# A gated-attention and mixture-of-experts layer on one core: a third set of inner row buffers, another order of GpSimd's gathers, and later weight loads

## The chip, the cores and the metric

The kernel runs on one core of a Trainium2 chip, in float32. The metric is the device time of one execution in microseconds (us). The kernel before was timed in three runs.

## The reference, cut to what matters

4096 tokens of width 256 pass through a gated attention block and then through a feed-forward block of "mixture of experts" form. Only the second block is touched. Each of its three linear layers (gate, up, down) has eight experts and its own router. Every token goes to the two experts with the highest logits, and the two products are added with softmax weights:

```
def _moe_linear(x, router_w, expert_w):       # x [T,din], router_w [E,din], expert_w [E,dout,din]
    logits = x @ router_w.T
    vals, idx = jax.lax.top_k(logits, 2)
    probs = jax.nn.softmax(vals, axis=-1)
    ...
g = _moe_linear(xt, router_gate, w_gate)      # 256 -> 1024
u = _moe_linear(xt, router_up, w_up)          # 256 -> 1024
inter = jax.nn.silu(g) * u
d = _moe_linear(inter, router_down, w_down)   # 1024 -> 256
```

## The kernel before, in words

**Slots and products.** The tokens of each linear layer are sorted by expert into slots of 128 rows (71 slots a layer). One slot is one product. The order of all 213 products g is fixed: gate slots 0 to 38 (g 0 to 38), up slots 0 to 38 (g 39 to 77), the other gate slots (g 78 to 109), the other up slots (g 110 to 141), and the down slots (g 142 to 212, `DOWN.base` is 142). TensorE turns the rows of slot g+1 (L1204) and then multiplies slot g with its expert's weights (L1230). ScalarE (L914) and VectorE (L1774) copy a half each of a gate or up product out of PSUM, and ScalarE stores it to the table `sorted_d` in HBM (L925, 512 KB, three slots `y_s`).

**Tiles.** An inner tile t is 128 tokens in their own order, 32 in all. For it the kernel gathers four blocks of 128 rows of 1024 (512 KB each): two gate products and two up products of each token, by indirect DMAs that GpSimd issues (L715 in `gather_products`; `c_got` counts the landings). ScalarE scales the first row of each pair (L933, or L935 and L936), VectorE adds the second (L1782, L1785), ScalarE takes the silu (L938), VectorE multiplies (L1795, which signals `c_done` of the tile). ScalarE stores the tile to `inter_d` (L952), TensorE turns it in the middle of a product (L1241) and multiplies it with the down router (L1248). The first 16 tiles are done at the products of `INNER_A`, two in five products from g = 85 to 122, and the other 16 at down slots 2 to 17 (`INNER_DOWN`, one at each product).

**Even tiles.** For even tiles the gate half is made earlier: `gather_gate_early(n)` fetches the two gate blocks of tile 2n (L702) and ScalarE and VectorE make silu(g) of them at the products in `EARLY_H` (L943, L1800, L948), in place of x, which waits in HBM. So at its own product an even tile needs two gathers and an odd one four. GpSimd issues early gathers three products ahead, in the loop that also gathers the rows of product g+7.

**Buffers.** `in4[0]` and `in4[1]` hold four blocks each, for even and for odd tiles, so that the gathers of tile t+2 wait for `c_done` of tile t. An even tile uses only the blocks 2 and 3 of `in4[0]`.

**GpSimd in the down stage.** At down slot s it runs, in this order: the gather of the rows of slot s+4 (L681), the scatter of the result of slot s-1 (L721, which waits for ScalarE's copy L908), and the gathers of tile t+2, which wait for `c_done` of tile t (t = 14+s).

**Weights.** SyncE loads expert weights of 1 MB one after another (L530 and L492), each after the products that use the old ones.

## Time and profile before

| what | before |
|---|---|
| median of three runs | 1349.93 us (1347.79 to 1350.66) |
| the profiled execution's own time | 1346.25 us |
| its span, first to last instruction | 1344.5 us |
| mean granted TensorE clock | 0.979 of full speed |
| matrix multiplications (PE) busy | 93% of the span |
| VectorE, ScalarE, GpSimd busy | 44%, 34%, 33% |
| DMA | 331.66 MB, 247 GB/s over the span |

The span is what the rows speak of. The profiled execution took 1.75 us more than its span and 3.7 us less than the median of the runs. PE is TensorE's matmul, PEld its weight load, DVE VectorE, ACT ScalarE, POOL GpSimd, SP SyncE; a q behind a name is the engine's sequencer. A matmul's end is modelled, so that a busy PE can hide short waits; waits are better read from the starts of the groups.

### The profile page before, as it was taken

The numbers are of one execution on the slowest core, as the hardware profiler recorded it, in microseconds if no ns is written. First come the engines' busy times: TensorE is split into PE (matmuls) and PEld (weight loads), VectorE is DVE, ScalarE is ACT, GpSimd is POOL, SyncE is SP. The second block draws the span as 40 slices with busy tenths as digits, with TensorE's granted clock in tenths as the row PEclk, the third lists the DMA queues.
The fourth block names the chain that finished last, engine by engine and source line by source line (L and its number), as shares of the span: only waits on it lengthen the run. The fifth ranks groups of instructions, "written<-read, shape, count | busy, mean of one in ns | idle before, by whom it ended". The sixth has DMA issues, their size and how long they took to land.

```text
span 1344.5 us, 18701 instructions
## 1 busy us (share of the span) xinstructions
PE 1250.9 (93%) x5412; PEld 817.1 (61%) x5412; DVE 595.7 (44%) x1549; ACT 462.5 (34%) x819; POOL 447.9 (33%) x451
## 2 busy tenths in 40 slices
PE   4999999997999999999999998999788899999992
PEld 2445548886544444444455554545777798888882
DVE  6455333558456472222244444472355562112323
ACT  2343331332322223333244544533344432222322
POOL 3000010112322223342434445331666525444430
PEclk9999999999999999999999999999889899999997
DMA  6222264451995459865899999897988865485545
GB/s 209 107 94 94 94 271 167 160 200 38 328 358 192 169 198 384 321 242 209 306 393 420 410 352 415 332 338 267 322 302 314 302 263 176 155 280 163 183 141 199
DMA packets 95602, 331.66 MB, mean 247 GB/s; under 512 B 13824, under 2 KB 27008, under 8 KB 86048
## 3 DMA queue, kind: packets, MB, share of 16 engines
q0 software_dynamic: 38880, 132.28, 28.7%
q1 hardware_dynamic: 25664, 101.41, 20.2%
q10 hardware_dynamic: 30976, 96.90, 18.2%
q8 instruction: 49, 0.80, 0.2%
q14 instruction: 33, 0.27, 0.1%
HBM read 200.65 MB, written 129.89 MB: 246 GB/s over the span
## 4 chain that ended last, share of the span: by engine, by line
PE 76%; DMA 10%; DVE 6%; POOL 3%; ACT 2%; issue 2%; ACTq 0%; DVEq 0%; POOLq 0%; SPq 0%
PE bank L1230 45%; DMA arena<-sorted,pos_up 6%; PE bank L1204 6%; PE bank L1050 4%; PE bank L1044 4%; PE bank L1116 3%; DMA sorted<-arena 3%; PE bank L1248 2%; PE bank L1105 2%; PE bank L1102 2%; PE bank L1072 2%; POOL arena L715 2%; PE bank L1241 2%; PE bank L1038 1%; PE bank L1025 1%
## 5 line engine op out<-in xcount | busy, mean ns | idle before, releaser
L1230 PE MATMUL bank<-arena 128*128 x2272 | 784.5, 492 | 6.9 <-ACT arena L893 4.5
L1230 PEld LDWEIGHTS bank<-arena 128*128 128x128 f32 x2272 | 419.4, 193 | 232.8 <-issue 206.6
L1774 DVE COPY arena<-bank 128x512 f32<-128x512 f32 x142 | 98.0, 690 | 279.7 <-PE bank L1230 201.7
L687 POOL DMA_INDIRECT arena<-x_d,ids x142 | 137.7, 970 | 238.4 <-PE bank L1204 177.5
L914 ACT ACTIVATE arena<-bank 128x512 f32<-128x512 f32 x142 | 84.6, 596 | 319.3 <-PE bank L1230 250.8
L1204 PEld LDWEIGHTS bank<-ident,arena 128*128 128x128 f32 x852 | 105.1, 145 | 63.6 <-issue 56.5
L1204 PE MATMUL bank<-ident,arena 128*128 128x128 f32 x852 | 130.2, 276 | 6.4 <-DMA arena<-x_d,ids 5.3
L721 POOL DMA_INDIRECT y_d<-arena,slots x71 | 76.0, 1070 | 140.7 <-ACT arena L908 136.1
L893 ACT ACTIVATE arena<-bank 128x256 f32<-128x256 f32 (+1 forms) x213 | 96.4, 452 | 72.0 <-PE bank L1204 70.5
L1857 DVE COPY arena<-bank 128x512 f32<-128x512 f32 x65 | 44.8, 691 | 146.8 <-PE bank L1204 146.1
L681 POOL DMA_INDIRECT arena<-inter_d,ids x71 | 69.1, 973 | 60.6 <-DVE slots L1725 27.7
L715 POOL DMA_INDIRECT arena<-sorted,pos_up x64 | 65.3, 1021 | 65.1 <-DVE arena L1795 24.7
L908 ACT ACTIVATE arena<-bank 128x256 f32<-128x256 f32 x71 | 27.1, 382 | 150.3 <-PE bank L1230 144.3
L1248 PEld LDWEIGHTS bank<-rd_sb,arena 128*128 128x128 f32 x512 | 62.8, 193 | 8.9 <-ACT arena L957 4.3
L1241 PE MATMUL bank<-ident,arena 128*128 128x128 f32 x256 | 37.8, 296 | 32.0 <-DVE lg L1806 17.2
L1241 PEld LDWEIGHTS bank<-ident,arena 128*128 128x128 f32 x256 | 31.5, 152 | 47.0 <-DVE arena L1795 43.0
L1248 PE MATMUL bank<-rd_sb,arena 128*128 128x8 f32 x512 | 59.4, 252 | 0.0
L1785 DVE SCALAR_TENSOR_TENSOR arena<-arena,comb_up 128x1024 f32<-128x1024 f32 x32 | 41.0, 1281 | 41.1 <-ACT arena L933 41.1
L1116 PE MATMUL bank<-arena 128*128 128x256 f32 x256 | 57.4, 382 | 1.6 <-DVE arena L1458 1.6
L1050 PE MATMUL bank<-arena 128*128 128x512 f32 x128 | 56.5, 593 | 1.8 <-DVE arena L1415 1.8
L657 POOL TENSOR_SCALAR arena<-arena,gamma_col,beta_col 128x512 f32<-128x512 f32 x8 | 10.2, 1280 | 143.1 <-ACT arena L821 143.1
L1044 PE MATMUL bank<-arena 128*128 128x512 f32 x128 | 57.1, 599 | 0.0
(231 smaller groups left out, 1209.2 us busy)
## 6 DMA issues: line engine op xcount, KB each, us to landing
sorted<-arena ACTq DMA_DIRECT2D x142, 512.0 KB, 6.1
arena<-in_w_gate SPq DMA_DIRECT2D x16, 1024.0 KB, 7.7
arena<-in_w_up SPq DMA_DIRECT2D x16, 1024.0 KB, 8.7
inter_d<-arena ACTq DMA_DIRECT2D x32, 512.0 KB, 6.4
gate_d<-arena SPq DMA_DIRECT2D x8, 1024.0 KB, 3.9
v_d<-arena SPq DMA_DIRECT2D x8, 1024.0 KB, 3.9
arena<-gate_d SPq DMA_DIRECT2D x8, 1024.0 KB, 4.9
arena<-v_d SPq DMA_DIRECT2D x8, 1024.0 KB, 6.8
```

The costliest lines, as they stand in the source:

```text
L687: pool.indirect_dma_start(rows_in[b], None, x2_d[0:known, :], indexed(ids[r][:, s:s + 1]))\
L715: pool.indirect_dma_start(in4[t % 2][k], None, sorted_d[r][0:known, :], indexed(at)).then_inc(c_got[t % 2].sem, 16)
L893: ins = act.activation(rows_t[g % 2][:, 0:w], bank[2 * (g % 2)][:, 0:w], ACT.Copy)
L914: ins = act.activation(y[:, 0:512], bank[4 + 2 * (g % 2)][:, :], ACT.Copy)
L1044: ins = pe.matmul(bank[3 + c % 2][:, :], wh_sb[:, k, HID + c * P:HID + (c + 1) * P], nt_s[b][:, k, :], start=(k == 0), stop=(k == KD - 1))
L1050: ins = pe.matmul(bank[5 + s % 2][:, :], nt_s[b][:, k, s * P:(s + 1) * P], wh_sb[:, k, 0:HID], start=(k == 0), stop=(k == KD - 1))
L1116: ins = pe.matmul(bank[4 + h][:, (s % 2) * D:(s % 2 + 1) * D], gated[c][:, s * P:(s + 1) * P], wo_sb[:, c, :], start=(c == 0), stop=(c == ...
L1204: ins = pe.transpose(bank[2 * (g % 2) + k // 4][:, (k % 4) * P:(k % 4 + 1) * P], rows[:, k * P:(k + 1) * P], ident[:, :])
L1230: ins = pe.matmul(bank[4 + 2 * (g % 2) + h][:, 0:w], rows_t[g % 2][:, k * P:(k + 1) * P], w_sb_all[:, ds(slab * SLAB + (k * width + h * w) ...
L1241: ins = pe.transpose(bank[first + 2 * (k // 4)][:, (k % 4) * P:(k % 4 + 1) * P], inter[t % 2][:, k * P:(k + 1) * P], ident[:, :])
L1248: ins = pe.matmul(bank[first][:, 0:E], inter_t[:, k * P:(k + 1) * P], rd_sb[:, k, :], start=(k == 0), stop=(k == KI - 1))
L1774: dve.tensor_copy(y_s[g % Y_SLOTS][:, 512:1024], bank[5 + 2 * (g % 2)][:, :])\
```

## The change

It has six parts.

1. Up rows of inner tiles get three sets of buffers (`up_of`): the two halves of `in4[0]` for even tiles by turns, and the upper half of `in4[1]` for odd ones. The gate rows of odd tiles stay in the lower half of `in4[1]`. Even tiles are fetched four tiles ahead (`next_in_set`), odd ones two ahead as before.
2. At product 79 GpSimd gathers the tiles 0, 1 and 2 (eight gathers in place of six). At the down stage's start the gathers of tile 18 are added.
3. In the down stage the gathers of the next inner tile come first at each slot, before the rows of slot s+4 and the scatter.
4. The first eight early gate rows are at the products 51, 54, ... 72, before at 44, 48, ... 72. The second early block always lies in `ring`, and GpSimd waits for the last early tile before it uses `ring` for down rows.
5. Four loads of gate weights wait until product 55 is done (before they followed the up weights at once).
6. The last down weights (expert 7) wait for the landing of tile 16's gathers; before they waited for product 141. The last up weights are issued outside of the loop, by a wait for the same count as before.

```
-EARLY_H = {44 + 4 * n: n for n in range(HELD_H)}
+EARLY_H = {51 + 3 * n: n for n in range(HELD_H)}
...
+def inner_set(t):
+    return t // 2 % 2 if early(t) else 2
...
 def got_inner(t):
-    return sum(16 * (2 if early(k) else 4) for k in range(t % 2, t + 1, 2))
+    return 32 * (t // 4 + 1) if early(t) else 64 * (t // 2 + 1)
...
+def next_in_set(t):
+    return t + 4 if early(t) else t + 2
...
+        up_of = [in4[0][2:4], in4[0][0:2], in4[1][2:4]]
...
+            sp.wait_ge(y_mm.sem, AT[UP, SURE] - 8)
             for e in range(HELD):
                 load_slab(e, e, w_gate)
...
             load_as_freed(3, w_up, GATE)
+            sp.wait_ge(y_mm.sem, AT[UP, FIRST])
+            load_expert(E - 1, w_up)
+            expert_landed(3 * E + E - 1)
             sp.wait_ge(routed.sem, UP_B.n + 1)
             load_as_freed(4, w_down, UP)
+            sp.wait_ge(c_got[inner_set(HT)].sem, got_inner(HT))
+            load_expert(E - 1, w_down)
+            expert_landed(4 * E + E - 1)
...
                 if early(t):
-                    ks = [k for k in ks if k >= 2]
-                if t >= 2 and (ks[0] == 0 or early(t)):
+                    ks = range(2, 4)
+                    if t >= 4:
+                        pool.wait_ge(c_done.sem, t - 4 + 1)
+                elif t >= 2 and ks[0] == 0:
                     pool.wait_ge(c_done.sem, t - 2 + 1)
...
-                    for t in range(2):
+                    for t in range(3):
                         gather_products(t)
-                if g in INNER_A and INNER_A[g] + 2 < HT:
-                    gather_products(INNER_A[g] + 2)
+                if g in INNER_A and next_in_set(INNER_A[g]) < HT:
+                    gather_products(next_in_set(INNER_A[g]))
...
+            pool.wait_ge(h_g.sem, 2 * HELD_H)
...
             gather_products(HT + 1, range(2, 4))
+            gather_products(HT + 2)
             for s in range(1, NT):
+                if s in INNER_DOWN and next_in_set(INNER_DOWN[s]) < T:
+                    gather_products(next_in_set(INNER_DOWN[s]))
...
                     gather_rows(DOWN.base + s + AHEAD_DOWN)
                 if s >= 1:
                     scatter_rows(s - 1)
-                if s in INNER_DOWN and INNER_DOWN[s] + 2 < T:
-                    gather_products(INNER_DOWN[s] + 2)
```

## Rows read from the trace of the kernel before

**Rows 1.** The page, part 4: the chain that ended last, by line.
```profile
PE bank L1230 45%; DMA arena<-sorted,pos_up 6%; PE bank L1204 6%; PE bank L1050 4%; PE bank L1044 4%; PE bank L1116 3%; DMA sorted<-arena 3%; PE bank L1248 2%; PE bank L1105 2%; PE bank L1102 2%; PE bank L1072 2%; POOL arena L715 2%; PE bank L1241 2%; PE bank L1038 1%; PE bank L1025 1%
```

**Rows 2.** The timeline of PE at products 47 and 48 (start us, duration us).
```profile
522.13 3.60 PE L1230 MATMUL bank<-arena 128*128 x8
...
528.95 5.37 PE L1230 MATMUL bank<-arena 128*128 x8 [2.99 <-ACT arena L893]
```

**Rows 3.** The chain, 500 to 530 us (start us, us, what).
```profile
507.49 8.46 DMA sorted<-arena
...
516.12 9.07 DMA sorted<-arena
```

**Rows 4.** The timeline of POOL, the first early gather.
```profile
501.58 0.94 POOL L702 DMA_INDIRECT x_sb<-sorted,pos_gate  x1 [8.19 <-issue]
```

**Rows 5.** Windows: busy us by engine, PEclk, DMA share, GB/s.
```profile
656.00:792.00 136.00, 135.52 (x555) 77.26 (x553) 61.63 (x118) 60.38 (x102) 57.26 (x61) 1.00 1.02 406
...
944.00:1088.00 144.00, 119.82 (x757) 108.59 (x756) 72.03 (x147) 65.10 (x97) 87.48 (x81) 0.92 0.87 309
```

**Rows 6.** The timeline of POOL: the ninth early gather.
```profile
796.19 0.94 POOL L702 DMA_INDIRECT x_sb<-sorted,pos_gate  x1 [13.81 <-issue]
```

**Rows 7.** The chain, 780 to 840 us: tile 13's fourth gather.
```profile
807.41 16.93 DMA arena<-sorted,pos_up
```

**Rows 8.** The timeline of PE: tile 12 turned, in product 115.
```profile
816.82 1.97 PE L1241 MATMUL bank<-ident,arena 128*128 128x128 f32 x8 [5.53 <-DVE arena L1795]
```

**Rows 9.** The chain, 930 to 960 us.
```profile
932.98 6.97 DMA sorted<-arena
...
942.03 5.42 DMA arena<-sorted,pos_up
```

**Rows 10.** The timeline of SP, 925 to 1000 us.
```profile
932.35 0.35 SPq L492 DMA_DIRECT2D arena<-in_w_down  x1
```

**Rows 11.** Line L925, stores issued from 612 to 646 us.
```profile
DMA to landing us min/median/max: 2.7/2.7/2.8
```

**Rows 12.** Line L1795, 957 to 1083 us: `c_done` of odd tiles 17 to 31.
```profile
L1795 DVE TENSOR_TENSOR arena<-arena x8: 1224/1224/1225, 957.9 to 1082.0; 128x1024 f32<-128x1024 f32 x8
```

**Rows 13.** The timeline of DVE: tile 19's last step, tile 20's first.
```profile
976.06 1.22 DVE L1795 TENSOR_TENSOR arena<-arena 128x1024 f32<-128x1024 f32 x1
...
980.76 1.28 DVE L1785 SCALAR_TENSOR_TENSOR arena<-arena,comb_up 128x1024 f32<-128x1024 f32 x1 [1.59 <-ACT arena L933]
```

**Rows 14.** The timeline of POOL between tiles 19 and 21.
```profile
976.47 1.68 POOL L721 DMA_INDIRECT y_d<-arena,slots  x1 [4.21 <-ACT arena L908]
978.46 0.96 POOL L715 DMA_INDIRECT arena<-sorted,pos_gate  x1 [0.31 <-issue]
...
980.97 1.88 POOL L715 DMA_INDIRECT arena<-sorted,pos_up  x1 [0.30 <-issue]
```

**Rows 15.** The chain: fourth gathers of tiles 19 and 21.
```profile
964.08 8.26 DMA arena<-sorted,pos_up
...
983.16 7.08 DMA arena<-sorted,pos_up
```

**Rows 16.** Line L715, 960 to 1072 us (tiles 19 to 31).
```profile
DMA to landing us min/median/max: 4.5/5.3/8.9
```

**Rows 17.** Line L715, tile 31's fourth gather.
```profile
L715 POOL DMA_INDIRECT arena<-sorted,pos_up x1: 1520/1520/1520, 1071.2 to 1071.2; - x1
...
DMA to landing us min/median/max: 6.5/6.5/6.5
```

**Rows 18.** The timeline of PE: two turns, one product apart.
```profile
981.84 1.07 PE L1204 MATMUL bank<-ident,arena 128*128 128x128 f32 x8
...
988.78 1.07 PE L1204 MATMUL bank<-ident,arena 128*128 128x128 f32 x8
```

**Rows 19.** Line L681, the whole span: gathers of down rows.
```profile
DMA to landing us min/median/max: 4.1/4.7/15.4
```

**Rows 20.** Line L681, 940 to 1075 us.
```profile
DMA to landing us min/median/max: 6.1/7.1/8.9
```

More of the change, by code:

```diff
@@ L362, in block_kernel @@
         h_of = [x_flat[:, n * INNER:(n + 1) * INNER] for n in range(HELD_H)]
-        second_y = [ring[:, b * INNER:(b + 1) * INNER] for b in range(2)], in4[0][0:2]
+        second_y = [ring[:, b * INNER:(b + 1) * INNER] for b in range(2)]
+        up_of = [in4[0][2:4], in4[0][0:2], in4[1][2:4]]
         out_in = [in8[:, c * 2 * INNER:(c + 1) * 2 * INNER].rearrange("p (t k d) -> p t k d", k=2, d=D)
@@ L408, in block_kernel @@
         y_scattered = [sig(f"y_scattered{b}") for b in range(OUT_SLOTS)]
-        c_got = [sig(f"c_got{b}") for b in range(2)]
+        c_got = [sig(f"c_got{b}") for b in range(3)]
         h_got = [sig(f"h_got{b}") for b in range(2)]
@@ L547, in _ @@
             sp.wait_ge(y_mm.sem, AT[GATE, FIRST])
-            for b in range(2):
-                sp.wait_ge(c_got[b].sem, got_inner(b))
+            for t in range(2):
+                sp.wait_ge(c_got[inner_set(t)].sem, got_inner(t))
             for e in range(HELD, E):
@@ L555, in load_as_freed @@
             def load_as_freed(n, w, before):
[L557 removed]
+                with sp.Fori(0, E - 1) as e:
                     products = sp.value_load(run_counts[before][0:1, ds(e, 1)], min_val=AT[before, FIRST] + 1,
@@ L700, in gather_gate_early @@
                 known = (FIRST if t < HT else NT) * P
-                for k, into in enumerate((h_of[n % HELD_H], second_y[n // HELD_H][n % 2])):
+                for k, into in enumerate((h_of[n % HELD_H], second_y[n % 2])):
                     pool.indirect_dma_start(into, None, sorted_d[GATE][0:known, :],
```

20 lines of the change are left out of this document (10 added, 10 removed).

## The prediction

> **What bounds the kernel now.** I read the chain that ended last first, then the waits behind its DMA pieces, then each stage's pace. TensorE is busy 93% of the span, and 45% of the chain are the products themselves (L1230); beside them 6% are landings of gathered up rows and 3% stores of products [rows 1]. The products can't get shorter by this change, only the waits between them. The chain names four places.
>
> First, products 47 and 48 start 6.82 us apart, where product 47 itself takes 3.60 [rows 2]. The chain there runs through two stores in a row, 8.46 and 9.07 us to land [rows 3], with three slots for stores. Just before, GpSimd had sat 8.19 us at the first early gather, then issued two early pairs and the rows that had piled up [rows 4].
>
> Second, from 656 to 792 us the DMA engines are full (share 1.02, 406 GB/s), and yet TensorE is busy 135.5 of 136 us [rows 5]. After that GpSimd waits 13.81 us for the gate stores ahead of early gather 9 [rows 6]. Behind it stand the up gathers of tile 12 and all four of tile 13; the last of these takes 16.93 us [rows 7], and product 115 waits 5.53 us for tile 12 [rows 8].
>
> Third, at the handover to the down stage the last up store takes 6.97 us, and only then may GpSimd fetch tile 16 (5.42 us for the second gather) [rows 9]. Beside that store runs a load of 1 MB of down weights, issued 0.63 us ahead of it [rows 10].
>
> Fourth, the down slots 3 to 17. Two turns without a wait are 6.94 us apart [rows 18], so two slots are 13.88 us. But `c_done` of the odd tiles 17 to 31, seven steps, takes 1082.0 - 957.9 = 124.1 us, 17.73 a step [rows 12]. That is 3.85 us of waiting and half clock for each odd tile, 27 us in all; the clock's mean is 0.92 [rows 5]. What holds a step is a ring: odd gathers land, the tile is made, GpSimd fetches the next odd tile into the same buffers. From the landing of tile 19's last gather (964.08 + 8.26 = 972.34) [rows 15] to its `c_done` (976.06 + 1.22 = 977.28) [rows 13] are 4.94 us. Then the scatter, begun 976.47, runs 1.68 us, because it stood ahead of the gathers; they begin at 978.46, 1.18 after `c_done` [rows 14], and the fourth at 983.16, 5.88 after [rows 15]. For tile 17 the same distance was 964.08 - 959.1 = 4.9. The mean landing follows: 17.73 - 4.94 - 5.4 = 7.4 us, between 4.5 and 8.9 for single gathers [rows 16].
>
> **The change, part by part.**
>
> *Early rows and gate weights later (parts 4, 5).* Gathers 1 to 3 leave the stretch in which the up weights land, and GpSimd no longer waits for gate stores. What product 48 loses is 6.82 - 3.65 = 3.17 us of start, and 5.37 - 3.60 = 1.77 at half clock, 4.9 together [rows 2]. I take all of it as gained. The four gate weights (4 MB) and the early pairs, now each third product, meet from product 55 on. By the store latencies above, 9 us is where the stores begin to hold a product. I charge 0.5 us; if they stall as product 48 did, 4.9. New: the early gather n waits for VectorE's step n-2, which with a distance of 3 comes some 5 us after GpSimd gets there. The rows are seven products ahead, which hides it. Sum: 4.4 gained, 0 to 5.5.
>
> *Third set, even tiles four ahead, in the gate half (parts 1, 2).* Tile 12 no longer waits: its gathers go out at tile 8, before GpSimd's 13.81 us. But tile 13, which is odd, keeps its place: tile 14's pair now stands ahead of it where tile 12's stood. The DMA engines are full, so it lands again at 807.41 + 16.93 = 824.34, is made at 829.3, and product 117 waits for it. The wait moves from 115 to 117, with what is gained at 115 lost there. Two more gathers (1 MB) at product 79 take 1.05 / 0.406 = 2.6 us of a full DMA, which odd tiles may see. I take 0, with 5 us (the wait of product 115) either way. The gathers hold back seven rows of GpSimd's by 2.5 us, under the lead of seven products.
>
> *Last down weights later (part 6).* The last up store then shares the DMA with one other store alone. A quiet store lands in 2.7 us [rows 11], so the gain is at most 6.97 - 2.7 = 4.3; two stores together (the other was issued just ahead) I put at 4.4, so 2.6 gained, 0 to 4.3. The load itself now lies beside tile 17's gathers; expert 7's slots are the last of the down stage, so nothing waits for it. The last up weights wait for the same count: 0.
>
> *Inner gathers first (part 3).* This is the largest term. The first gather follows `c_done` by the usual 0.3 us gap, and the fourth by 0.3 + 3 x 1.255 (two gathers are 980.97 - 978.46 apart) = 4.07 us, in place of 5.4 on average [rows 14]. The landing is the unknown. It is 6.5 us for tile 31 [rows 17], 7.1 for tile 21 and 8.3 for tile 19 [rows 15]; the mean is 7.4. An earlier issue stands less beside the next tile's store and the down rows, so I take 6.9, between best and mean. Step: 4.07 + 6.9 + 4.94 = 15.9 us. Seven steps gain 7 x (17.73 - 15.9) = 12.8. The ends: with a landing of 8.9, 17.9 a step, no gain; TensorE's pace of 13.88 is the floor, 27 gained. The waits that stay, 2 us, are short of those behind which the clock fell in rows 2.
>
> VectorE's two-input operation L1785 starts at 980.76, 3.5 after `c_done` [rows 13], and the third gather, begun in it, took 1.88 instead of 0.96 [rows 14]. Now the fourth will start in it; the like case is tile 31, 1.52 long with 6.5 to land, so it is inside the 6.9 [rows 17]. The Trainium skill (SBUF — State Buffer, "Who interferes with whom") says that a VectorE instruction with two SBUF inputs and a GpSimd instruction that reads SBUF exclude each other for the whole instruction. The trace agrees in kind. By that rule alone the fourth would wait out 0.7 us more a step, 5 us in all, and the time would be 1335.
>
> *What moves behind.* Down rows of slot s+4 and the scatter now follow the wait for `c_done` and the gathers. After an odd tile the row gather goes out at 4.07 + 1.5 + 0.3 = 5.9 us. The first turn after `c_done` is that of slot s+2, at 981.84; that of slot s+4 is two products on, 981.84 - 977.28 + 2 x 6.94 = 18.4 us after `c_done` [rows 13, 18]. That leaves 12.5 us; landings there are 6.1 to 8.9 [rows 20]. Cost 0. The scatter's buffer is wanted three slots on: 0. GpSimd's ten DMAs a step (12.6 us by 1.255, some 14 with the long ones) fit in 15.9. Even tiles, four ahead, cost nothing; they were fetched in time before. The wait for the last early tile is over long before.
>
> **Sum.** 4.4 + 0 + 2.6 + 12.8 = 19.8 us from the profiled execution's 1346.25, so 1326.4. That execution was 3.7 under the median of the runs; from the median it is 1330.
>
> **Rivals.**
>
> *A. Odd gathers are held by bandwidth, not by their place.* Then landing and issue shift against each other: fetched 1.3 us sooner, they land 0.9 to 1.5 slower. For it: share 0.87 in this stretch at a slower pace than the coming one [rows 5]. Against: tile 31's four landed fast, the fourth in 6.5 [rows 17], in that same load. Only 0.4 us a step remain, 3; total 10, 1340.
>
> *B. TensorE sets the pace.* If the fourth gather lands in under 13.88 - 4.07 - 4.94 = 4.9 us, the odd ring no longer waits. Single gathers do in 4.5 [rows 16], but as first of four. Then 27 + 2.6 + 4.4 = 34, 1316. The Trainium skill (DMA: Bandwidth & Descriptors, "Anatomy of one DMA — SWDGE (gpsimd) path") gives 2.0 us plus bytes over 436 GB/s, an estimate of 3.2 us for 512 KB, and by it the time would be 1316 too; the 7.1 and 8.26 of rows 15 are against it.
>
> *C. Slower: down rows late behind the new waits.* Rows of slot s+4 stand behind `c_done` and four gathers. It decides from a landing over 12.5 us, and 15.4 has been seen once elsewhere [rows 19]. Then each of eight odd slots waits 2.9 us and falls to half clock (1.8), 38 us, against 20 gained: 1368. Against: 8.9 at most in this stretch [rows 20].
>
> *D. No change.* The full DMA from 656 us on takes back what comes before it (4.4), product 117 and its neighbours wait 5 us more, the other odd tiles of the gate half 1 to 2 each, and A holds: 10 - 4.4 - 5 is about 0, 1349. It needs all of them.
>
> **How the numbers follow.** The forecast, steps of 15.2 to 16.8 us, is 1324 to 1337, chance 0.57. A 0.18, B 0.15, C 0.05, D 0.05. The range reaches from B to A with their uncertain ends of 1 to 2 us: 1316 to 1342. It leaves out C, D and the tail of B. A measurement of this kernel tells 0.2%, 2.7 us, from no change. Faster: forecast, A, B and a little of D, 0.91; same 0.04; slower 0.05.
>
> **What would show it.** After the change the chain goes from L1795 straight to L715 in the down stage, not through the scatter L721. `c_done` of odd tiles is 15 to 17 us apart. The wait at product 48 is gone. Tile 12 is in time at 115 and product 117 waits 5 to 7 us. The last up store lands in 4 to 5 us. I am wrong if the fourth odd gather lands in more than 8 us or less than 5, if turns (L1204) in the down stage wait for `inter_d` rows, or if stores hold products 55 to 65.

## The result and the profile after

The kernel after runs in 1343.46 us (median of nine, 1339.91 to 1345.53). On the same chip the kernel before has 1350.25 (nine runs, 1346.95 to 1357.1). The ratio is 0.9941, 95% interval 0.9921 to 0.9961. The change makes the kernel faster by 0.4 to 0.8%, 8 us in the middle, where 19.8 were forecast; the range 1316 to 1342 misses the median by 1.5 us. The profiled execution took 1342.18, its span is 1340.4, against 1344.5 before.

I compared the two traces product by product (the time from the end of one product to the end of the next). Where they differ:

| products | what | after minus before, us |
|---|---|---|
| 15, 16 | unchanged code, a wait that differs from execution to execution | +5.5 |
| 46 to 56 | the early rows and gate weights | -6.0 |
| 63, 64 | two new waits for product stores | +1.4 |
| 91 to 107 | odd tiles 3 to 9 of the gate half | +1.5 |
| 115, 117 | tiles 12 and 13 | -6.8, +9.9 |
| 144 | the handover to the down stage | -4.4 |
| 147 to 157 | the ring of odd tiles | -6.1 |
| all others | | +0.9 |

The sum is -4.1, the difference of the spans. The first line is not the change's: the two products take 9.3 us together in the profiled execution of before, 14.7 here, and 9.5 to 14.2 in those of the fifteen kernels below, where no edit touches them. Without it the change's own parts sum to some 10 us in this pair. Lines are renumbered: L1230 is L1251 now, L1204 L1225, L1241 L1262, L1795 L1817, L1785 L1807, L715 L735, L702 L719, L681 L698.

Part 4 of the page after, the chain that ended last by line, to be read beside [rows 1]:

```profile
PE bank L1251 41%; DMA arena<-sorted,pos_up 7%; DMA sorted<-arena 6%; PE bank L1225 5%; PE bank L1071 4%; PE bank L1065 4%; PE bank L1137 3%; PE bank L1126 2%; PE bank L1123 2%; PE bank L1093 2%; POOL arena L735 2%; PE bank L1269 2%; PE bank L1262 1%; DVE arena L1817 1%; PE bank L1059 1%
```

Landings of gathered up rows went from 6% to 7% and stores from 3% to 6%: what went out of the chain elsewhere partly came back as transfers.

The timeline of PE at products 47 and 48, then at 62 and 63, beside [rows 2]; and the chain's stores just before, beside [rows 3]:

```profile
527.67 3.60 PE L1251 MATMUL bank<-arena 128*128 x8
...
531.33 3.60 PE L1251 MATMUL bank<-arena 128*128 x8
...
586.89 3.67 PE L1251 MATMUL bank<-arena 128*128 x8 [0.52 <-ACT arena L915]
...
591.16 3.67 PE L1251 MATMUL bank<-arena 128*128 x8 [0.37 <-issue]
```

```profile
567.99 8.47 DMA sorted<-arena
...
576.62 8.85 DMA sorted<-arena
```

Product 48 follows 47 after 3.66 us, without a wait and at full clock. The pair of late stores is not gone, it has moved by 60 us, to where the gate weights and early pairs now meet; but there it costs little.

Windows of the same stretches as [rows 5] (busy us by engine, PEclk, DMA share, GB/s):

```profile
656.00:792.00 136.00, 134.28 (x540) 75.47 (x539) 61.62 (x116) 59.88 (x101) 60.18 (x64) 1.00 1.02 408
944.00:1088.00 144.00, 126.16 (x817) 114.72 (x816) 74.98 (x157) 66.54 (x100) 85.24 (x84) 0.96 0.90 335
```

The DMA is as full as before in the first. In the second the mean clock rose from 0.92 to 0.96, and the DMA share from 0.87 to 0.90.

The timeline of POOL at early gather 9, the chain's landing of tile 13, and the timeline of PE at tiles 12 and 13, beside [rows 6 to 8]:

```profile
799.80 1.29 POOL L719 DMA_INDIRECT x_sb<-sorted,pos_gate  x1 [14.52 <-issue]
```

```profile
811.38 16.70 DMA arena<-sorted,pos_up
```

```profile
814.15 1.09 PE L1262 MATMUL bank<-ident,arena 128*128 128x128 f32 x8
...
833.15 1.97 PE L1262 MATMUL bank<-ident,arena 128*128 128x128 f32 x8 [8.86 <-DVE arena L1817]
834.92 3.25 PE L1251 MATMUL bank<-arena 128*128 x4
```

Tile 12 is in time. Tile 13 is fetched behind the same GpSimd wait as before (14.52 now), lands in the same 16.7, and TensorE, which no longer waited for tile 12, waits for it 8.86 us; then it runs at half clock (1.97 and 3.25, where 1.09 and 1.88 are usual).

The handover: the chain's last up store, tile 16's second gather and tile 19's fourth, and SP's last load, beside [rows 9, 10, 15]:

```profile
938.97 3.37 DMA sorted<-arena
...
944.42 5.34 DMA arena<-sorted,pos_up
...
965.38 9.78 DMA arena<-sorted,pos_up
```

```profile
949.78 0.36 SPq L502 DMA_DIRECT2D arena<-in_w_down  x1
```

The store lands in 3.37 instead of 6.97 us. The 1 MB of weights, now asked at 949.78, is on its way with the gathers of the tiles 18 to 20, and tile 19's fourth gather is the slowest among those of the odd tiles 17 to 31.

The odd tiles' `c_done` (eight starts of L1817, beside [rows 12]), then POOL and DVE between tiles 21 and 23 (beside [rows 13, 14]), and the landings of the fourth gathers after it in the chain (beside [rows 15]):

```profile
L1817 DVE TENSOR_TENSOR arena<-arena x8: 1224/1225/1226, 960.1 to 1077.3; 128x1024 f32<-128x1024 f32 x8
```

```profile
996.22 0.96 POOL L735 DMA_INDIRECT arena<-sorted,pos_gate  x1 [1.86 <-DVE arena L1817]
...
999.97 1.55 POOL L735 DMA_INDIRECT arena<-sorted,pos_up  x1 [0.31 <-issue]
```

```profile
994.73 1.23 DVE L1817 TENSOR_TENSOR arena<-arena 128x1024 f32<-128x1024 f32 x1
...
999.43 1.28 DVE L1807 SCALAR_TENSOR_TENSOR arena<-arena,comb_up 128x1024 f32<-128x1024 f32 x1 [1.53 <-ACT arena L954]
```

```profile
999.97 7.93 DMA arena<-sorted,pos_up
...
1016.87 8.13 DMA arena<-sorted,pos_up
...
1033.97 7.54 DMA arena<-sorted,pos_up
```

Seven steps take 1077.3 - 960.1 = 117.2 us, 16.74 each, against 17.73 before. The first gather starts 0.26 us after `c_done` (994.73 + 1.23 = 995.96) and the fourth 4.01 after, as forecast; VectorE's L1807 begins 0.54 us ahead of the fourth, which is 1.55 us long instead of 0.94. The seven fourth gathers land in 9.8, 6.8, 7.9, 8.1, 7.5, 7.3 and 5.9 us, 7.6 in the mean; without the first, which lies beside the last down weights, 7.3. `c_done` comes 4.95 us behind the landing in five of the steps, 5.06 and 5.92 in the others.

Landings of L735 from 944 to 1072 us and of the down rows, L698, from 940 to 1075, beside [rows 16, 20]:

```profile
DMA to landing us min/median/max: 5.0/6.2/10.7
...
DMA to landing us min/median/max: 6.1/7.1/11.4
```

The first window begins earlier than that of [rows 16]; from 960 to 1072 us it reads 5.0/6.0/9.8, against 4.5/5.3/8.9 before, so the middle gather lands 0.7 us later than it did. No turn in the down stage waits for down rows.

### The profile page after: what moved, and what is told of

Its sections match the earlier page's. It is cut to its first block, busy times and chain, and to the rows that moved or that the text cites. A ratio compares the mean times of both kernels' runs of the same rounds, so it can differ in the third digit from the quotient of the medians.

```text
span 1340.4 us, 18683 instructions
## 1 busy us (share of the span) xinstructions
PE 1248.6 (93%) x5412; PEld 813.1 (61%) x5412; DVE 596.2 (44%) x1549; ACT 462.9 (35%) x819; POOL 443.6 (33%) x451
## 3 DMA queue, kind: packets, MB, share of 16 engines
q1 hardware_dynamic: 25664, 101.41, 20.2%
## 4 chain that ended last, share of the span: by engine, by line
PE 71%; DMA 15%; DVE 6%; ACT 3%; POOL 2%; issue 2%; ACTq 0%; DVEq 0%; POOLq 0%; SPq 0%
PE bank L1251 41%; DMA arena<-sorted,pos_up 7%; DMA sorted<-arena 6%; PE bank L1225 5%; PE bank L1071 4%; PE bank L1065 4%; PE bank L1137 3%; PE bank L1126 2%; PE bank L1123 2%; PE bank L1093 2%; POOL arena L735 2%; PE bank L1269 2%; PE bank L1262 1%; DVE arena L1817 1%; PE bank L1059 1%
## 5 line engine op out<-in xcount | busy, mean ns | idle before, releaser
L1251 PE MATMUL bank<-arena 128*128 x2272 | 782.6, 490 | 8.0 <-ACT arena L915 6.8
L1251 PEld LDWEIGHTS bank<-arena 128*128 128x128 f32 x2272 | 417.0, 192 | 234.4 <-issue 208.5
L1795 DVE COPY arena<-bank 128x512 f32<-128x512 f32 x142 | 98.1, 691 | 284.6 <-PE bank L1251 184.8
L1225 PEld LDWEIGHTS bank<-ident,arena 128*128 128x128 f32 x852 | 105.1, 145 | 64.1 <-issue 56.6
L1225 PE MATMUL bank<-ident,arena 128*128 128x128 f32 x852 | 130.2, 275 | 6.8 <-DMA arena<-x_d,ids 5.2
L741 POOL DMA_INDIRECT y_d<-arena,slots x71 | 72.4, 1019 | 114.0 <-ACT arena L930 107.3
L698 POOL DMA_INDIRECT arena<-inter_d,ids x71 | 69.3, 976 | 60.1 <-issue 19.8
L735 POOL DMA_INDIRECT arena<-sorted,pos_up x64 | 63.5, 992 | 56.9 <-DVE arena L1817 19.9
L1262 PE MATMUL bank<-ident,arena 128*128 128x128 f32 x256 | 36.7, 290 | 28.8 <-DVE lg L1828 14.5
L1262 PEld LDWEIGHTS bank<-ident,arena 128*128 128x128 f32 x256 | 30.6, 148 | 44.0 <-DVE arena L1817 40.0
L682 POOL TENSOR_TENSOR arena<-arena 128x1024 f32<-128x1024 f32 x8 | 18.9, 2372 | 113.6 <-ACT arena L870 113.6
```

The lines of the kernel that those rows point to most:

```text
L735: pool.indirect_dma_start(into, None, sorted_d[r][0:known, :], indexed(at)).then_inc(c_got[inner_set(t)].sem, 16)
L1225: ins = pe.transpose(bank[2 * (g % 2) + k // 4][:, (k % 4) * P:(k % 4 + 1) * P], rows[:, k * P:(k + 1) * P], ident[:, :])
L1251: ins = pe.matmul(bank[4 + 2 * (g % 2) + h][:, 0:w], rows_t[g % 2][:, k * P:(k + 1) * P], w_sb_all[:, ds(slab * SLAB + (k * width + h * w) ...
L1262: ins = pe.transpose(bank[first + 2 * (k // 4)][:, (k % 4) * P:(k % 4 + 1) * P], inter[t % 2][:, k * P:(k + 1) * P], ident[:, :])
L1795: dve.tensor_copy(y_s[g % Y_SLOTS][:, 512:1024], bank[5 + 2 * (g % 2)][:, :])\
```

## The experiments

The open questions: which part gives the gain, where the rest of the forecast went, and above all what makes the fourth odd gather land late. For that there are two explanations. By the first, the bytes beside it hold it (stores, down rows, even gathers), so that an earlier issue brings a later landing. By the second, it is held by its meeting with VectorE's two-input instruction L1807. One transfer lies between the two: the even tile's store (ScalarE, L973, 512 KB) follows that same VectorE instruction, so that whoever moves the one moves the other. No run tests it alone; what the traces say of it stands behind the second attempt. The expectations number theories as they were written down; the text here names them in words. Each run is timed against the kernel before on the same chip, whose medians were 1350.62 (e1 to e4), 1351.71 (e5, e6, e8, e11), 1349.16 (e11b, e12, e14, e15) and 1351.57 (e7, e16, e17).

**Order alone.** The kernel before with part 3 alone, two sets of buffers.

```diff
             for s in range(1, NT):
+                if s in INNER_DOWN and INNER_DOWN[s] + 2 < T:
+                    gather_products(INNER_DOWN[s] + 2)
...
                     scatter_rows(s - 1)
-                if s in INNER_DOWN and INNER_DOWN[s] + 2 < T:
-                    gather_products(INNER_DOWN[s] + 2)
```

> The kernel before with part 3 alone: in the down stage the gathers of the next inner tile come ahead of the down rows and the scatter; two sets of buffers, even tiles two ahead. Theory 1 (landing grows as the issue gets earlier): the fourth gather is issued 4.0 us after c_done in place of 4.9 to 5.9, lands in 7.4 to 8, the step of odd tiles falls from 17.7 to 16.4 to 17.0, the time by 4 to 8 us, ratio 0.994 to 0.997. Rival (the third set is what lets the order pay): even tiles two ahead become late, TensorE also waits at even slots, and the gain is under 2 us. Rival of the forecast on record (landing 6.9): 13 us, ratio 0.990.

Measured: 1342.49, ratio 0.9934 (0.991 to 0.9959), no different from the whole change. The profiled execution was the slowest of the twelve (1351.79), so its waits may be longer than usual. The waits at 48, 115 and 144 are all there (10.3, 10.8 and 14.4 us from product to product). The odd steps are 16.67, the same as with the whole change. POOL, the fourth gather of tile 23, and its landing in the chain:

```profile
1005.44 1.56 POOL L715 DMA_INDIRECT arena<-sorted,pos_up  x1 [0.31 <-issue]
```

```profile
1005.44 7.51 DMA arena<-sorted,pos_up
```

So neither the third set nor even tiles four ahead make the landing late: with two sets it is the same.

**Everything but the order.** The kernel after with the gathers behind the rows and the scatter again.

```diff
-                if s in INNER_DOWN and next_in_set(INNER_DOWN[s]) < T:
-                    gather_products(next_in_set(INNER_DOWN[s]))
...
                     scatter_rows(s - 1)
+                if s in INNER_DOWN and next_in_set(INNER_DOWN[s]) < T:
+                    gather_products(next_in_set(INNER_DOWN[s]))
```

> The changed kernel with GpSimd's old order in the down stage (rows, scatter, then inner gathers). Theory 1: the step goes back to 17.4 to 17.8 us, and 5 to 7 us of the gain are lost: ratio to before 0.998 to 1.000. Rival (the order is worth nothing, the gain of the down stage came from the third set alone): steps stay at 16.7 us, ratio 0.994.

Measured: 1352.44, 1.0003 (0.9972 to 1.0034), steps of 18.15. By the medians the other five parts together are worth nothing, with some 4 us either way in the interval.

**Old starts.** The kernel after without parts 4 and 5.

```diff
-EARLY_H = {51 + 3 * n: n for n in range(HELD_H)}
+EARLY_H = {44 + 4 * n: n for n in range(HELD_H)}
...
-            sp.wait_ge(y_mm.sem, AT[UP, SURE] - 8)
```

> The changed kernel with the early gate rows again at 44, 48, ... 72 and the four gate weight loads right after the up weights. Theory: product 48 waits again, 4.7 us are lost, ratio to before 0.997 to 0.998. Rival: the stores of products 63 and 64, which wait 1.4 us in the changed kernel, and the gate half gain it back, under 2 us lost, ratio 0.995.

Measured: 1345.42, 0.9961 (0.9934 to 0.9989). Product 48 took 4.5 us in the profiled execution, with small waits at 45, 47, 54 and 56. Its wait is not a fixed one: the four kernels with the old starts show 8.6 (before), 10.3 (order alone), 4.5 (here) and 3.65 us for it, the last without a wait (the run below with the late block and two sets). By the medians the parts are worth some 2 us with overlapping intervals; the products 44 to 72 take 111.9 us in the mean of those four traces and 108.9 in the thirteen with the new starts, 3 us less.

**Old last load.** The kernel after with the last down weights after product 141.

```diff
-            sp.wait_ge(c_got[inner_set(HT)].sem, got_inner(HT))
+            sp.wait_ge(y_mm.sem, AT[UP, NT - 1] + 1)
```

> The changed kernel with the load of expert 7's down weights again right after product 141. Theory: the last up store lands in 6 to 7 us instead of 3.4, tile 16 waits 3.6 us longer; but the gathers of tiles 20 and 19 no longer meet this load, so tile 19's fourth lands in 7.5 instead of 9.8 and gives 2 us back: ratio to before 0.995 to 0.996. Rival: tile 19's slow landing has another cause, and the whole 3.6 to 4.4 us are lost: 0.997.

Measured: 1347.33, 0.997 (0.9945 to 0.9995). The chain of this kernel, the last up store and tile 19's fourth gather:

```profile
937.47 7.22 DMA sorted<-arena
...
967.57 6.99 DMA arena<-sorted,pos_up
```

The store is back at 7.22, and the gather at 6.99 from 9.78. Product 144 takes 13.95 against 10.24 in the kernel after, product 147 8.35 against 12.85. So what the part wins at the handover it loses three products later, beside the load's bytes. With the load where the kernel after has it, tile 19's fourth gather took 9.3 to 11.0 us in seven of nine traces; with the load ahead or far behind, and the new order, 5.9 to 7.7 in seven. What is left of the part is not settled: by the medians this kernel is 3.9 us slower than the kernel after, with overlapping intervals, and from product 142 to 160 its trace takes 152.8 us, where the kernel after and four others with its load and ring take 149.5 to 155.9, mean 152.7.

**The last load later still.** It waits for the last inner tile; expert 7's slots come much later.

```diff
-            sp.wait_ge(c_got[inner_set(HT)].sem, got_inner(HT))
+            sp.wait_ge(c_done.sem, T)
```

> The changed kernel with the last down weights loaded after the last inner tile (c_done of all 32). Theory 3 (tile 19's fourth gather lands in 9.8 us because of this load beside it): it lands in 6 to 8, the first step is 15 to 16.7 instead of 18.7, product 144 keeps its 4.4 us: 2 to 4 us gained over the changed kernel, ratio 0.991 to 0.993. Rival: the step stays at 18 or more, ratio 0.994.

Measured: 1340.6, 0.9938 (0.9916 to 0.996). Tile 19's fourth gather lands in 7.0, product 147 takes 7.33, the first step is 15.98. In the trace product 147 is short, and 144 (11.67) keeps most of its gain. In time it does not show: the median is 2.9 us lower than the kernel after's, but from another batch, and the ratio to the kernel before is the same (0.9938 and 0.9941).

**Two ahead in the gate half.** The kernel after with even tiles two ahead before product 142.

```diff
-                    if t >= 4:
-                        pool.wait_ge(c_done.sem, t - 4 + 1)
+                    back = 2 if t < HT else 4
+                    if t >= back:
+                        pool.wait_ge(c_done.sem, t - back + 1)
```

> The changed kernel with even tiles two ahead in the gate half (two tiles fetched at product 79), four ahead only in the down stage. Theory 1 (the third set only moves the wait of product 115 to 117): product 115 waits again some 6 us and 117 little, together 2 to 3 us less than the 9 us of 117 alone, so the time is 1 to 4 us lower than the changed kernel's: ratio to before 0.991 to 0.994. Rival (four ahead does save): 2 to 5 us higher, 0.996 to 0.998.

Measured: 1340.42, 0.992 (0.9891 to 0.995). Products 115 and 117 take 12.19 and 4.79, 16.98 together; in the kernel after 4.77 and 15.81, 20.58. Four ahead is a loss of 3.6 us at this place, and of 4.0 over the products 91 to 130, in these two traces.

**Second early block later.** The block's first GpSimd wait stood ahead of tile 13's gathers; it is moved behind.

```diff
-EARLY_H.update({113 + 3 * n: HELD_H + n for n in range(HELD_H)})
+EARLY_H.update({116 + 11 * n // 4: HELD_H + n for n in range(HELD_H)})
```

> The changed kernel with the second block of early gate rows at products 116, 118, 121, ... 135 in place of 113, 116, ... 134. Theory 2 (tile 13 lands late because GpSimd stands 14.5 us before early gather 9 and its pair and tile 14's go ahead of tile 13's four): GpSimd issues tile 13's gathers at c_done of tile 11, some 6 us sooner, product 117 waits under 2 us, 7 to 11 us are gained over the changed kernel: ratio 0.986 to 0.989. Rival (the full DMA holds tile 13 whatever the order, by bytes): the landing stays late, under 3 us gained, 0.992 or more.

Measured: 1332.54, 0.987 (0.9841 to 0.9899), 11 us better than the kernel after. POOL, tile 13's first gather, and PE at tiles 12 and 13:

```profile
801.59 0.94 POOL L735 DMA_INDIRECT arena<-sorted,pos_gate  x1 [6.22 <-DMA sorted<-arena]
```

```profile
815.00 1.04 PE L1262 MATMUL bank<-ident,arena 128*128 128x128 f32 x8
...
825.08 1.09 PE L1262 MATMUL bank<-ident,arena 128*128 128x128 f32 x8
```

Tile 13's gathers go out at `c_done` of tile 11 plus 0.27 us, and no longer 7.4 us after it (807.64 against 800.28 in the kernel after); the last lands in 11.8 instead of 16.70. In the kernel after GpSimd's wait itself ends at 799.80, ahead of that `c_done`: what stood in tile 13's way were six gathers that had piled up behind the wait, and their bytes. Both waits are gone, and products 115 and 117 take 4.53 and 4.74. This confirms that the block held tile 13, and it is the largest gain of a single edit in the study (the order alone gained 8 us).

**The same with two sets.** The kernel of the first experiment with that edit.

```diff
-EARLY_H.update({113 + 3 * n: HELD_H + n for n in range(HELD_H)})
+EARLY_H.update({116 + 11 * n // 4: HELD_H + n for n in range(HELD_H)})
```

> The kernel before with two edits only: inner gathers first in the down stage, and the second early block at 116, 118, ... 135. Two sets, the early starts and the weight loads as before. Theory (the third set gives nothing, products 115 and 117 and the ring are all of the gain): product 115 waits under 2 us, because GpSimd reaches tile 12's pair before it stands; step 16.7; 7 to 8 us below the kernel with the order alone: ratio 0.986 to 0.989. Rival (four ahead is needed in the gate half): tile 12 or 13 still waits 4 us or more, ratio 0.991 or more.

Measured: 1335.55, 0.9901 (0.987 to 0.9932). Products 115 and 117 are as short. What two sets lack is at tile 14: product 120 takes 10.39, against 5.72 with three. The third set is worth up to 3 us of the median (4 by the ratios, with overlapping intervals), once the block does not spoil it; this kernel lacks parts 4 to 6 too.

**VectorE behind the gathers, first attempt.** GpSimd raises a semaphore after the odd tile's four gathers, and VectorE's L1807 of the even tile waits for it.

```diff
+                if t > HT + 1 and not early(t):
+                    pool.sem_inc(odd_asked.sem, 1)
...
                 dve.wait_ge(c_z0.sem, t + 1)
+                if early(t) and t > HT:
+                    dve.wait_ge(odd_asked.sem, (t - HT) // 2)
```

> The changed kernel, where in the down stage VectorE's first step of an even tile (18 to 30) waits until GpSimd has issued the four gathers of the odd tile. Theory 4 (the fourth gather is long, 1.55 us, and lands late, 7.3 to 8.5, because it meets VectorE's two-input operations; where it did not, it landed in 5.7 to 6.0): it is 0.94 us long and lands in 5.6 to 6.5, the step falls to 15 to 15.8, even tiles are 1.5 us later and wait 0.5 to 1 each; net 2 to 6 us gained over the changed kernel, ratio 0.989 to 0.993. Rival (the DMA's load sets the landing): 0.94 us long, but 7 us or more to land, steps 16.5, and the waits of the even tiles are lost: 0.995 or more.

Measured: 1342.68, 0.9937 (0.9917 to 0.9956). The fourth gather was still 1.56 us long in six of seven steps: VectorE did not wait, and nothing was tested. In the trace all seven increments stand 0.04 to 0.07 us behind `c_done`, some 0.2 us ahead of the first of the four gathers (for tile 25 at 1015.21; the gathers begin at 1015.43), though the code has them behind the fourth.

**Second attempt.** A one-column memset on GpSimd carries the signal.

```diff
-                    pool.sem_inc(odd_asked.sem, 1)
+                    pool.memset(asked[:, :], 0.0).then_inc(odd_asked.sem, 1)
```

> As the run before it of this kind, but the signal that VectorE waits for is given by a small GpSimd memset behind the four gathers (in that run GpSimd's bare semaphore increment came ahead of the fourth gather's end, so that VectorE never waited). Theory 4 (the meeting with VectorE makes the fourth gather land late): the fourth is 0.94 us long, lands in 5.6 to 6.5, steps of 15 to 15.8, even tiles 1.5 us later. Rival (DMA load): 0.94 us long and 7 us or more to land, steps 16.5 to 17.

Measured: 1335.55, 0.9891 (0.9852 to 0.9929). POOL, the fourth gather of tile 25; DVE, the instruction that now waits; and the odd `c_done`:

```profile
998.12 0.94 POOL L737 DMA_INDIRECT arena<-sorted,pos_up  x1 [0.30 <-issue]
```

```profile
999.28 1.34 DVE L1813 SCALAR_TENSOR_TENSOR arena<-arena,comb_up 128x1024 f32<-128x1024 f32 x1 [3.23 <-POOL asked L740]
```

```profile
L1823 DVE TENSOR_TENSOR arena<-arena x8: 1224/1225/1226, 960.3 to 1070.9; 128x1024 f32<-128x1024 f32 x8
```

All fourth gathers are 0.94 long. The steps are (1070.9 - 960.3) / 7 = 15.8, the last six 15.5, although each even tile is now done 7.77 us behind the odd one, where 6.02 was usual. So a later VectorE instruction gives the quicker step. That it does so by ending the meeting is not shown, because the edit moves a second thing: the even tile's `c_done`, and with it its store, which now goes out 3.8 us behind the fourth gather instead of 2.0. The traces speak for the store. By the DMA packets in the trace of the kernel after, the store of tile 24 was moved from 1021.2 to 1025.0 us, and tile 25's fourth gather, issued at 1016.87, landed at 1025.0; GpSimd's queue moved 360 GB/s in the 2 us before and 241 beside the store. In the quickest kernel below the same store's packets begin at 1005.8, and the gather had landed at 1005.7. And in the old order a gather that met VectorE was among the quick ones. The fourth gather of tile 21 in the kernel before did not meet it (0.95 us long), had the store 0.17 us behind it and landed in 7.08; that of tile 23 met it (1.52), had the store 3.25 us behind it and landed in 6.3. POOL, ACT and the chain for tile 21:

```profile
983.16 0.95 POOL L715 DMA_INDIRECT arena<-sorted,pos_up  x1 [0.30 <-issue]
```

```profile
983.33 0.33 ACTq L952 DMA_DIRECT2D inter_d<-arena  x1
```

```profile
983.16 7.08 DMA arena<-sorted,pos_up
```

POOL, ACT and L715's landing from 1000 to 1001 us for tile 23:

```profile
1000.10 1.52 POOL L715 DMA_INDIRECT arena<-sorted,pos_up  x1 [0.30 <-issue]
```

```profile
1003.35 0.34 ACTq L952 DMA_DIRECT2D inter_d<-arena  x1
```

```profile
DMA to landing us min/median/max: 6.3/6.3/6.3
```

All fourth gathers of the tiles 21 to 31 by these two things, in the kernels that have the odd tile's store and the even gathers where the kernel after has them (the last row goes by the step, less 4.0 and 4.95 us; in the first row it was the third gather that met VectorE and took 1.9 us):

| order of GpSimd, kernels | fourth meets VectorE | store behind it, us | gathers | landing, mean (range), us |
|---|---|---|---|---|
| old, two | no | 0.2 to 1.5 | 6 | 7.8 (6.8 to 9.1) |
| old, two | no | 2.4 | 1 | 6.4 |
| old, two | yes | 3.2 to 3.7 | 5 | 6.4 (6.1 to 6.6) |
| new, ten | yes | 2.0 | 46 | 7.9 (6.5 to 8.5) |
| new, ten | yes | 3.3 | 4 | 7.0 (6.5 to 8.0) |
| new, ten | no | 3.1 to 4.6 | 10 | 6.1 (5.6 to 7.1) |
| new, VectorE waits, two | no | 3.8 | 12 | 6.4 (6.0 to 7.3) |

With the store more than 3 us behind, the nine that met VectorE landed in 6.7 us in the mean and the 22 that did not in 6.3; with the store within 2.1 us, the 46 that met it in 7.9 and the six of the first row in 7.8. So the store's place goes with 1.2 to 1.5 us of landing, the meeting with 0.1 to 0.4. A run that moves the even tile's store alone is missing.

**Fewer bytes.** The kernel after without the up-row gathers of the even tiles 20 to 30, so that these tiles are made of old rows.

```diff
-    return 32 * (t // 4 + 1) if early(t) else 64 * (t // 2 + 1)
+    return 32 * (min(t, HT + 2) // 4 + 1) if early(t) else 64 * (t // 2 + 1)
...
-                if s in INNER_DOWN and next_in_set(INNER_DOWN[s]) < T:
+                if s in INNER_DOWN and next_in_set(INNER_DOWN[s]) < T and not early(INNER_DOWN[s]):
```

> The changed kernel without the gathers of even tiles 20 to 30, whose up rows are then old ones (the down routing of those tokens differs, so later products may differ a little). 1.05 MB of 5.5 MB a step are gone. Theory 5 (bytes hold the odd ring): the fourth gather lands in 6 us or less, the step falls to 15.3 or less. Theory 4 (the meeting with VectorE): the fourth is still 1.55 us long and lands in 7 to 8, the step stays at 16 to 16.7.

Measured: 1337.75 in its one run. Steps 16.41. The fourth gather is 1.55 long in six of seven, and these land in 6.6 to 8.2 us. Two of eight gathers of a step less take 0.3 us off the kernel after's 16.74. That is no effect that can be told: the ten traces with the new order and the full gathers have steps of 16.3 to 17.4 us. The even gathers are issued 3.8 to 5.9 us behind the fourth odd one; the even tile's store, 2.0 behind it, is still there in this run.

**The tile's store later.** In the down stage ScalarE stores the tile to `inter_d` behind the copies of the turned tile; for odd tiles that is 1.3 to 2.7 us after `c_done`, no longer with the first gather.

```diff
-                act.wait_ge(c_done.sem, t + 1)
-                act.dma_start(inter_d[t * P:(t + 1) * P, :], inter[t % 2]).then_inc(c_stored[t % 2].sem, 16)
+                if t < HT:
+                    act.wait_ge(c_done.sem, t + 1)
+                    act.dma_start(inter_d[t * P:(t + 1) * P, :], inter[t % 2]).then_inc(c_stored[t % 2].sem, 16)
...
                 ins.then_inc(c_t_ready.sem, 1)
+                if t >= HT:
+                    act.wait_ge(c_done.sem, t + 1)
+                    act.dma_start(inter_d[t * P:(t + 1) * P, :], inter[t % 2]).then_inc(c_stored[t % 2].sem, 16)
```

> The kernel after with one move on ScalarE: in the down stage the store of an inner tile to inter_d is issued behind the five copies of the turned tile, not ahead of them. The store was issued at about the time of c_done, and so at the time of the first of the next odd tile's gathers. Theory 1 (what lies beside the gathers as bytes makes them late): the first three gathers land in 4.6 to 5.6 us instead of 5.0 to 6.3, the fourth by 0.5 us sooner, steps of the odd ring 16.3 instead of 16.7, 1340. Theory 4 (the fourth gather meets VectorE's two-input instruction, and that holds its landing): the store has no part in it, the fourth gather still lands in 7.3 or more where it is 1.55 us long, steps 16.7, 1343.

Measured: 1344.61, 0.9957 (0.9935 to 0.9978), steps of 17.16. Fourth gathers of tiles 21 and 23 in the chain, and the landings of L735 from 944 to 1080 us:

```profile
981.98 8.60 DMA arena<-sorted,pos_up
...
999.54 8.62 DMA arena<-sorted,pos_up
```

```profile
DMA to landing us min/median/max: 4.4/7.2/10.1
```

The first gathers land sooner (4.4 to 5.1 in five of the seven), the later ones all later, median 7.2 instead of 6.2. Tile 21's fourth was 0.94 long and took 8.60 all the same. The ten traces with the new order and the store in its old place have medians of 6.0 to 6.5 us, so this is an effect. Bytes beside the gathers do count: the odd tile's store is better ahead of them, where the code has it. The step and the time are within what the other kernels show.

**Two edits together, and three.** The late block with the late last load; and both with the memset signal.

```diff
+EARLY_H.update({116 + 11 * n // 4: HELD_H + n for n in range(HELD_H)})
...
+            sp.wait_ge(c_done.sem, T)
...
+                    pool.memset(asked[:, :], 0.0).then_inc(odd_asked.sem, 1)
```

> The changed kernel with the late second early block and the last down weights behind the last inner tile. If the two gains add up: 11 us of the late block and 2 to 3 of the load, product 144 waits under 5 us and tile 19's step is under 16.7: ratio 0.984 to 0.986. Rival (the load's place gains nothing): 0.987, as with the late block alone.

> The kernel after with the three edits that have each shown a gain: the second block of early gate rows at the products 116 to 135, the last down load behind the last inner tile, and VectorE's two-input step of an even tile behind the issue of the odd tile's four gathers. If the gains add: gate half 7 to 9 us less, odd steps 15.5 instead of 16.7 (7 us), first step 1 us: 1343.5 - 8 - 7 - 1 = 1327, ratio 0.983 to the kernel before. Rival (the quicker odd ring runs into another limit, so that the gains share one wait): 1331 or more, no better than the first two edits alone.

Measured: 1331.13, 0.9862 (0.9832 to 0.9893), and 1323.33, 0.9799 (0.9772 to 0.9826). The second is the best kernel of the study, 20 us under the kernel after. The window of its down slots, the landings of its gathers (L737) from 944 to 1060 us, and the odd `c_done`:

```profile
927.00:1061.00 134.00, 124.22 (x817) 111.40 (x815) 75.25 (x150) 66.76 (x101) 82.92 (x90) 0.99 0.93 343
```

```profile
DMA to landing us min/median/max: 5.2/6.2/7.5
```

```profile
L1823 DVE TENSOR_TENSOR arena<-arena x8: 1224/1224/1226, 947.8 to 1055.2; 128x1024 f32<-128x1024 f32 x8
```

The step is 15.34, the clock 0.99. Within the noise the gains add: 12.3 us by the first two edits (1343.46 - 1331.13) and 7.9 by the signal (1343.46 - 1335.55) are 20.2 together, and 20.1 were measured. These medians are from three batches; by the ratios it is 0.79% and 0.50%, 1.29% together, and 1.42% measured, where each has some 0.3% either way.

**All with the later store.** The three edits, and on top of them the store's move.

```diff
+                if t >= HT:
+                    act.wait_ge(c_done.sem, t + 1)
+                    act.dma_start(inter_d[t * P:(t + 1) * P, :], inter[t % 2]).then_inc(c_stored[t % 2].sem, 16)
```

> The kernel of e16 with the inner tiles' stores behind the copies as well. Theory 1: 0.3 us a step on top, 2 us, 1325. Theory 4: nothing on top, 1327; a loss if the down rows, which are gathered from inter_d, then come late.

Measured: 1331.4, 0.9863 (0.9825 to 0.99), steps of 16.65. All fourth gathers are 0.94 long here and land in 6.8 to 9.0. In this kernel the store's place costs 8 us. In the kernel after, where VectorE meets the gather, the same move cost 1 to 2 us, within the noise, and four gathers that met it landed in 6.9 to 8.6, mean 7.7, as the six do here without a meeting (also 7.7). And with the store later the signal brings little: 1331.4 here, 1331.13 with the two other edits and neither signal nor move. This too speaks against the meeting as what holds the landing.

## Why the prediction was wrong

**Inner gathers first: the term was mis-sized, 12.8 forecast, 6.1 to 6.9 measured.** The mechanism was right, and two of the three pieces of the step to 0.06 us: the fourth gather goes out 4.01 after `c_done` (4.07 forecast), and from its landing to `c_done` are 4.95 us (4.94). The chain does go from L1817 straight to L735. The failed step is the landing, "inside the 6.9": it was 7.6. Of the 5.9 us that are missing, 5 are the seven landings (2.9 of it tile 19's alone, beside the last down weights) and 1 is tile 31, whose `c_done` came 5.92 us behind its landing. The premise that failed is "an earlier issue stands less beside the next tile's store". Before, that store went out 0.2 us behind the fourth gather in three steps and 2.4 to 3.5 behind it in the other four; with the new order it goes out 2.0 us behind it in four of the seven steps here and in 46 of the 60 from tile 21 on in ten kernels, and such gathers land in 7.9 us. Tile 31's 6.5 us [rows 17] was no like case: its store stood 3.5 us behind. I had looked at VectorE's two-input instruction instead. It accounts for 0.61 us of the gather's own length; whether it holds the landing by more is not shown, and the store goes with the rest better (the table behind the second attempt). What is measured is both together: the 50 fourth gathers that met VectorE landed in 7.8 us in the mean, the twelve for which it waited in 6.4, 1.4 us a step. The Trainium skill (SBUF — State Buffer, "Who interferes with whom") has the exclusion, and the 1.55 against 0.94 us agrees with it in kind; the ten gathers of the table that began 0.2 to 0.4 us ahead of the VectorE instruction were 0.94 long and left it at its usual 1.28, so the other direction does not show. By that rule alone the forecast would have been 1335, 5 us nearer than mine. Two of the seven fourth gathers took more than the 8 us that I had named as a sign of being wrong.

Rival A, that an earlier issue meets more bytes, has the larger share by the table: the bytes are those of the stores. The moved store shows it, with landings of 7.2 us in the middle instead of 6.2 and, in the quickest kernel, 1.3 us more a step. That the even tiles' gathers have a part is not shown (0.3 us a step, within the noise). Rival B's 3.2 us by the Trainium skill (DMA: Bandwidth & Descriptors, "Anatomy of one DMA — SWDGE (gpsimd) path") is far from every gather here: none in the stage took less than 4.2 us, in any run.

**Third set in the gate half: forecast 0, measured a loss of 4.6.** The place was right (the wait goes from 115 to 117); "with what is gained at 115 lost there" was not. Tile 13's landing is tied to what piles up behind the early block's wait on GpSimd, not to TensorE. So TensorE lost at 117 all of the 6.8 it had gained at 115 and 3.1 us more: it waited in one piece of 8.86 instead of 5.53 and 1.11, and ran longer at half clock behind it; the small waits at 91 to 107, 1.5, come with four ahead in the other traces too (82.4 to 84.8 us for these products, 81.7 to 82.0 with two ahead). My bound of 5 either way held it. What I did not ask was why tile 13 is late: a GpSimd wait of 14 us stood in the rows [rows 6], and moving the block was worth more than the third set.

**Last down weights: forecast 2.6 at the store, measured 4.4 there.** The store landed in 3.37, not 4.4 us. "Nothing waits for it" was the error: true of the weights, not of their bytes, which hold tile 19's gathers (9.78 against 6.99, product 147 4.5 us longer). Between the traces of before and after the two cancel; by the medians the part may be worth up to 3.9 us.

**Early rows and gate weights: forecast 4.4, measured 4.6 in this pair** (6.0 at 46 to 56, less 1.4 at 63 and 64). The stores hold a product at 63, as I named it; in other runs of this code product 63 took up to 7.8 us, 4.2 more than usual. By the medians with and without the parts some 2 us are left, over all traces 3: the 8.6 us of product 48, on which the term stood, were one execution's, and luck has a part in the 4.6.

**Without a term:** the wait at product 15, 5.5 us between the two profiled executions. The forecast could not hold it, and between medians it cancels. Rival C did not come (down rows within 11.4, no turn waits); D did not come either, but half of its parts did.

What stays open: how the 1.4 us a step divide between the meeting with VectorE and the even tile's store, which no run moves alone; and whether the tile's store hurts in its later place by its bytes or by what it does to ScalarE's order.

## What to carry to other kernels

Follow a late landing back to the wait ahead of its issue, and ask what that wait is for: moving a block of early gathers by three products was worth more than a third set of buffers. When a transfer is moved because "nobody waits for it", look at whose bytes it will lie beside. And where a step is to start at a new moment, look at what the other engines do at that moment; here one VectorE instruction, held back, made 15.3 us a step of 16.9 (the same kernel without the signal), and it moved the next store as well. That is the last lesson: an edit that holds one engine back moves all that follows it, so look for what else moved before naming the cause.

## What the runs showed of the hardware

- A GpSimd gather of 512 KB that starts within a VectorE instruction with two inputs of 128 x 1024 is 1.55 us long, up to 1.88, instead of 0.94. One that starts 0.2 to 0.4 us ahead of the VectorE instruction is 0.94 long, and the VectorE instruction keeps its 1.28.
- A fourth gather with a 512 KB store issued 2.0 us behind it landed in a mean of 7.9 us; with the store 3.1 to 4.6 us behind, in means of 6.1 to 7.0 by group. These are traces side by side, not a run for it.
- A GpSimd semaphore increment right behind four indirect gathers stood 0.2 us ahead of the first of them in the trace, and VectorE did not wait; a memset of one column in its place (0.11 us) came after the fourth.
- A 512 KB store issued with the first of four gathers left the gathers of the stage a median of 6.0 to 6.5 us to land (ten traces); issued 1.3 us or more later, 7.2 and 7.1 (two).
- A load of 1 MB issued 12 us ahead of the gathers of an inner tile made the slowest of them 9.3 to 11.0 us in seven of nine traces, 5.9 to 7.7 without it.
